# One graph-attention, linear-attention and expert layer: the step list runs inside the projections, and the combine becomes one pipeline

## The edit

- The step list has no block of its own any more. VectorE works on it in 13 portions after the tiles 6 to 18 of the projections, TensorE turns its columns between tiles, and SyncE stores it among the tiles.
- The projections add the query embedding to the transposed rows on ScalarE, so that the products that spread it as a bias are gone; they store the mix's queries undivided, and a new table `xs` with the normed rows and the input rows, both with their biases already added by GpSimd.
- The sums of the edge loop are cleared during the projections, and its constants are set there; for the first three chunks GpSimd's gathers go at most three groups ahead.
- The combine multiplies the queries with a block-diagonal context that carries the denominators as extra columns, divides on VectorE, turns messages and mix together, and multiplies with `Wo` and `WP`. The first norm, the second norm and the gate follow inside the same loop, one, two and three chunks of five tiles behind.

```diff
...
+                h = i % 2
                 sp.wait_ge(s_kvb, 2 * i + 2)
-                sp.dma_start(d["kv"][i * P:(i + 1) * P, :], kvb[:, h, :]).then_inc(s_kv[h], 16)
-            each_tile(sp, store)
+                sp.dma_start(d["kv"][i * P:(i + 1) * P, :], kvb[:, h, :]).then_inc(s_out[h], 16)
+                sp.wait_ge(s_xb, 2 * i + 2)
+                sp.dma_start(d["xs"][i * P:(i + 1) * P, :], xs[:, h, :, :].rearrange("p a c -> p (a c)")).then_inc(s_out[h], 16)
+                sp.wait_ge(s_qb, i + 1)
+                sp.dma_start(d["qt"][:, :, i * P:(i + 1) * P].rearrange("a p n -> p a n"), qtb[:, h, :, :]).then_inc(s_out[h], 16)
+                if i == STEPS_AT + 3:
+                    step_rows()
+                if i == STEPS_AT + 13:
+                    step_breaks()
...
+            def residual_rows(i, h):
+                pool.wait_ge(s_xn, i + 1)
+                wait(pool, s_out[h], (i - h) * 24)
+                pool.tensor_tensor(xs[:, h, 0, :], xnb[:, i % 3, :], T["rb"][:, 0, :], ALU.add).then_inc(s_xb, 1)
+                pool.tensor_tensor(xs[:, h, 1, :], X[:, i, :], T["rb"][:, 1, :], ALU.add).then_inc(s_xb, 1)
...
                 q.close()
                 pool.tensor_copy(part(2), qf[:, h, :]).then_inc(s_q3, 1)
-            each_tile(pool, split)
+            residual_rows(0, 0)
+            for i in range(NT):
+                if i + 1 < NT:
+                    residual_rows(i + 1, (i + 1) % 2)
+                split(i, i % 2)
...
+                if i == 3:
+                    edge_constants()
+                if STEPS_AT <= i <= STEPS_AT + 6 + Q:
+                    steps(i - STEPS_AT)
+            v.wait_ge(s_ctx, NT)
+            q(v.tensor_copy(T["CTX"][:, :, :], ps_c[:, 0:2 * CW].rearrange("p (a c) -> p a c", a=2)))
...
-                wait(a, s_mm, i)
-                a.copy(xnT[:, h, :, :], ps_t[:, :, :]).then_inc(s_tc, 1)
+                wait(a, s_mm, i - 1)
+                for k in range(2):
+                    a.activation(enT[:, h, k, :], turned[:, k, :], ACT.Identity, bias=T["qe"][:, k:k + 1]).then_inc(s_te, 1)
+                a.copy(xnT[:, h, :, :], turned[:, :, :]).then_inc(s_tc, 1)
 
...
-                    for k in range(2):
-                        pe.matmul(ps_n[:, h, b, 0:c1 - c0], xnT[:, h, k, :], W[:, k, c0:c1], start=(k == 0), stop=(k == 1))
+                for k in range(2):
+                    pe.matmul(ps_n[:, h, 0, :], enT[:, h, k, :], W[:, k, 0:512], start=(k == 0), stop=(k == 1))
+                for k in range(2):
+                    pe.matmul(ps_n[:, h, 1, 0:C], enT[:, h, k, :], W[:, k, 512:768], start=(k == 0), stop=(k == 1))
+                if i == 0:
+                    pe.wait_ge(s_wm, 32)
+                for k in range(2):
+                    pe.matmul(ps_n[:, h, 1, C:2 * C], xnT[:, h, k, :], W[:, k, 768:1024], start=(k == 0), stop=(k == 1), skip_group_check=True)
+                for k in range(2):
+                    pe.matmul(ps_n[:, h, 2, 0:C], xnT[:, h, k, :], W[:, k, 1024:1280], start=(k == 0), stop=(k == 1))
...
+            pe.wait_ge(s_wg, 16 * 5)
             for i in range(NT):
+                if STEPS_AT + 4 <= i < STEPS_AT + 4 + Q:
+                    turn_steps(i - STEPS_AT - 4, i)
                 if i + 1 < NT:
                     turn(i + 1, (i + 1) % 2)
                 project(i, i % 2)
...
-def phase_steps(nc, sem, T, d, s_eg):
...
-            pool.memset(ACC[:, :], 0.0).then_inc(s_zero, 1)
             for c in range(NCH):
                 pool.wait_ge(s_ix, c + 1)
                 for g in range(CG):
+                    if c < KR:
+                        wait(pool, s_ku, c * CG + g - AHEAD + 1)
                     wait(pool, s_o, (c - KR) * CP + 2 * g + 2)
...
-                sp.dma_start(QT[:, :, n0:n1], d["qt"][:, :, n0:n1].rearrange("a p n -> p a n")).then_inc(s_qr[c], 16)
+                sp.dma_start(QT[:, :, n0:n1], d["qt"][:, :, n0:n1].rearrange("a p n -> p a n")).then_inc(s_xr[c], 16)
+                for n, t in enumerate((Y, X)):
+                    sp.dma_start(chunk(t, c), d["xs"][n0:n1, n * C:(n + 1) * C].rearrange("(t p) c -> p t c", p=P)).then_inc(s_xr[c], 16)
             nodes(0)
...
+            def scale_mix(i):
+
+                v.wait_ge(s_am, i + 1)
+                wait(v, s_t, i - 1)
+                rd = T["rd"][:, i % 2, :]
+                q(v.reciprocal(rd.rearrange("p (a h) -> p a h", a=2), ps_a[:, i % 2, 0:264].rearrange("p (x h) -> p x h", h=4)[:, ::65, :]))
+                v.scalar_tensor_tensor(out=AT[:, i % 2, :].rearrange("p (h d) -> p h d", d=MD), in0=rd.unsqueeze(2).broadcast_to([P, MH, MD]), scalar=1.0e6,
+                                       in1=ps_a[:, i % 2, 4:4 + C].rearrange("p (h d) -> p h d", d=MD), op0=ALU.min, op1=ALU.mult).then_inc(s_as, 1)
+
...
+            scale_mix(0)
+            for c in range(NC_ + 2):
                 for k in range(CT_):
-                    head(c * CT_ + k)
-                    if k == 0 and c >= 1:
+                    i = c * CT_ + k
+                    if i + 1 < NT:
+                        scale_mix(i + 1)
+                    if k == 0 and 1 <= c <= NC_:
                         variance(c - 1)
-                    if k == 1 and c + 1 < NC_:
+                    if k == 1 and 1 <= c <= NC_:
+                        inverse_deviation(c - 1)
+                    if k == 1 and c >= 2:
+                        residual(c - 2)
+                    if k == 2 and c >= 2:
+                        variance(c - 2)
+                    if k == 2 and c + 1 < NC_:
                         messages(c + 1)
-                    if k == 3 and c >= 1:
-                        inverse_deviation(c - 1)
-            variance(NC_ - 1)
-            inverse_deviation(NC_ - 1)
...
-                    for i in tiles(c - 1):
...
+                            deviation(c - 1)
+                        if k == 1:
+                            a.wait_ge(s_rc, len(norms))
+                        if 1 <= k <= 3:
+                            for t in ((0, 1), (2, 3), (4,))[k - 1]:
+                                scale_row((c - 1) * CT_ + t)
+                    if 2 <= c < NC_ + 2:
+                        if k == 2:
+                            deviation(c - 2)
+                        if k == 3:
+                            a.wait_ge(s_rc, len(norms))
+                        if k >= 3:
+                            for t in ((0, 1), (2, 3, 4))[k - 3]:
+                                second_norm((c - 2) * CT_ + t)
+                    if i >= GL:
+                        gate_turned(i - GL)
             a.wait_ge(s_sq, len(norms) + 1)
             a.activation(T["LG"][:, :, :], T["LG"][:, :, :], ACT.Exp).then_inc(s_a, 1)
...
+            def mix(i):
+                pe.wait_ge(s_xr[i // CT_], 48)
+                wait(pe, s_as, i - 1)
+                for a in range(2):
+                    m = pe.matmul(ps_a[:, i % 2, a * 132:(a + 1) * 132], QT[:, a, i * P:(i + 1) * P], MB[:, a, :], start=True, stop=True)
+                m.then_inc(s_am, 1)
+
+            def turn(i):
+                pe.wait_ge(s_ms, i // CT_ + 1)
+                pe.wait_ge(s_as, i + 1)
+                wait(pe, s_tc, i - 1)
                 for k in range(2):
-                    m = pe.transpose(ps_t2[:, n % 2, k * P:(k + 1) * P], rows[:, k * P:(k + 1) * P], T["ident"][:, :])
+                    pe.transpose(ps_t2[:, i % 2, k * P:(k + 1) * P], VB[:, i, k * P:(k + 1) * P], T["ident"][:, :])
+                for k in range(2):
+                    m = pe.transpose(ps_t2[:, i % 2, C + k * P:C + (k + 1) * P], AT[:, i % 2, k * P:(k + 1) * P], T["ident"][:, :])
                 m.then_inc(s_t, 1)
 
+            def product(i):
+                pe.wait_ge(s_tc, i + 1)
+                wait(pe, s_q, i - 1)
+                for n, w in enumerate(("Wo", "WP")):
+                    for k in range(2):
+                        m = pe.matmul(ps_y[:, i % 2, n * C:(n + 1) * C], mT[:, i % 2, 2 * n + k, :], T[w][:, k, :], start=(k == 0), stop=(k == 1))
+                m.then_inc(s_pr, 1)
...
-                        m = pe.matmul(T["ps_s2"][:, i * NEXP:(i + 1) * NEXP], mT[:, n % 2, k, :], T["GW"][:, k, :],
-                                      start=(k == 0), stop=(k == 1))
-                m.then_inc(s_pr, 1)
-                if n + 1 == NT:
-                    turn(n + 1)
+            pe.wait_ge(s_wo, 16)
+            pe.wait_ge(s_wp, 16)
+            for i in range(NT + GL):
+                if i + 2 < NT:
+                    mix(i + 2)
+                if i + 1 < NT:
+                    turn(i + 1)
+                if i >= GL:
+                    gate_turn(i - GL)
+                if i < NT:
+                    product(i)
+                if i == GL:
...
```

More of the change, by code:

```diff
@@ L40 @@
 RGR = KR * CG
+AHEAD = 3
 A = C + H
@@ L90, in load_values, with phase_project @@
                                                     skip_runtime_bounds_check_because="the step list holds node blocks only")[1]
```

(221 more changed lines are left out.)

476 lines of the change are left out of this document (165 added, 311 removed).

## The program it belongs to

```python
xn = layernorm(x)
# gnn: 4 heads of 64
enh = xn + 0.1 * query_emb
Q, K, V = enh @ Wq + bq, enh @ Wk + bk, enh @ Wv + bv
scores = sum(Q[dst] * (K[src] + 0.2 * rel_w[edge_type])) / 8      # per head
w = segment_softmax(scores, dst)
agg = segment_sum(w * V[src], dst)
msgs = where(deg > 0, agg, V)
gnn = layernorm(msgs @ Wo + bo + xn) * gamma + beta
# mix: linear attention, 8 heads of 32, over all nodes
q, k, v = elu(xn @ Wq.T) + 1, elu(xn @ Wk.T) + 1, xn @ Wv.T
context = k.T @ v                                                  # per head
attn = (q @ context) / max(q @ sum(k), 1e-6)
mix = attn @ Wproj.T + bproj
x = x + gnn + mix
# ffn: 8 experts, top 2
xf = layernorm(x)
probs = softmax(xf @ gate_w + gate_b)
x = x + sum(probs[e] * (gelu(xf @ W1[e] + b1[e]) @ W2[e] + b2[e]) for e in top2)
```

## Baseline

| | before |
|---|---|
| time, median of 3 | 1477.87 us (1474.3 to 1478.89) |
| the profiled execution | 1476.36 us, span 1474.6 us |
| busy: PE, DVE, ACT, POOL | 1154.0, 983.3, 813.5, 706.4 us |
| projections, with their loads | 0 to about 184 us |
| step list and mix matrices, with their stores | about 184 to 250 us |
| edge loop | about 250 to 1002 us |
| combine | about 1002 to 1165 us |
| its first pass (heads) | about 1038 to 1113 us |

### Its profile

How to read it: one execution, slowest core, us unless ns; L and a number is a source line. 1 busy time by engine, 2 the same in 40 slices (tenths; PEclk the granted TensorE clock), 3 DMA queues, 4 the chain that set the end, 5 groups by cost and what they waited for, 6 DMA issues and landing times. The chain is left out here.

```text
span 1474.6 us, 26337 instructions
## 1 busy us (share of the span) xinstructions
PE 1154.0 (78%) x7207; PEld 872.6 (59%) x7208; DVE 983.3 (67%) x2208; ACT 813.5 (55%) x2887; POOL 706.4 (48%) x785
## 2 busy tenths in 40 slices
PE   6999971588888888888888888871766479999960
PEld 3566671356666666666666666640655359999950
DVE  3555352699999999999999999921689651212115
ACT  1333201047787878787878777783323127676740
POOL 1344400777666666666666666304052065454520
PEclk9999955579999999999999999986886589999985
DMA  6111105788777777777777777408001452222218
GB/s 168 40 44 50 44 26 134 226 243 225 216 210 215 212 215 211 214 214 210 217 207 214 209 217 211 134 1 274 17 0 54 148 163 69 67 68 68 68 43 260
DMA packets 120618, 214.81 MB, mean 146 GB/s; under 512 B 22854, under 2 KB 78672, under 8 KB 120504
## 3 DMA queue, kind: packets, MB, share of 16 engines
q0 software_dynamic: 43456, 138.49, 33.2%
q1 hardware_dynamic: 77048, 74.94, 16.8%
HBM read 187.52 MB, written 25.84 MB: 145 GB/s over the span
## 5 line engine op out<-in xcount | busy, mean ns | idle before, releaser
L584 POOL DMA_INDIRECT KV<-kv,ixs x464 | 452.1, 974 | 229.7 <-issue 115.6
L599 ACT ACTIVATE KV<-KV,WS 128x65 f32<-128x65 f32 x1856 | 469.4, 336 | 20.0 <-ACT RR L625 16.9
L688 PE MATMUL ps_o<-KV,PM 128*128 128x260 f32 x928 | 256.8, 400 | 17.1 <-DVE PM L796 8.1
L672 PE MATMUL ps_qe<-Q,PT 128*128 x1392 | 201.3, 285 | 6.6 <-DVE KV L785 6.6
L688 PEld LDWEIGHTS ps_o<-KV,PM 128*128 128x128 f32 x928 | 161.0, 193 | 63.5 <-issue 30.1
L672 PEld LDWEIGHTS ps_qe<-Q,PT 128*128 128x128 bf16 x1392 | 139.8, 101 | 56.7 <-issue 9.3
L694 PE MATMUL ps_o<-ACC,ident 128*128 x464 | 155.6, 417 | 0.3 <-DVE ACC L806 0.3
L663 PE MATMUL ps_u<-rel,OT 64*128 64x64 bf16 x1392 | 62.6, 194 | 109.2 <-DVE OT L768 96.9
L785 DVE TENSOR_TENSOR KV<-KV,ps_qe 128x512 f32<-128x512 f32 x232 | 147.3, 672 | 0.3
L791 DVE TENSOR_REDUCE S<-KV 128x16 f32<-128x1024 f32 x116 | 141.5, 1220 | 7.3 <-DVE CR L834 0.2
L778 DVE TENSOR_TENSOR KV<-KV,ps_u 128x1024 f32<-128x1024 f32 x116 | 139.7, 1204 | 9.0 <-DMA KV<-kv,ixs 9.0
(11 more groups left out here) (309 smaller groups left out, 1621.7 us busy)
## 6 DMA issues: line engine op xcount, KB each, us to landing
dlb<-dl_rows SPq DMA_DIRECT2D x116, 128.0 KB
W<-in_f_W_dram SPq DMA_DIRECT2D x16, 512.0 KB, 6.1
tyb<-ty_rows SPq DMA_DIRECT2D x116, 64.0 KB
KV<-kv,ixs POOLq DMA_INDIRECT x464
kv<-kvb SPq DMA_DIRECT2D x25, 258.0 KB, 2.4
X<-in_x_dram SPq DMA_DIRECT2D x10, 640.0 KB, 10.5
YF<-ytab SPq DMA_DIRECT2D x8, 640.0 KB, 8.9
VB<-kv SPq DMA_DIRECT2D x5, 650.0 KB, 8.8
```

The lines of the kernel that those rows point to most:

```text
L584: pool.indirect_dma_start(kv[:, c % KR, n, :], None, d["kv"], bass.IndirectOffsetOnAxis(ap=T["ixs"][:, c % KR, n:n + 1], axis=0)).then_inc ...
L599: m = a.activation(part, part, ACT.Copy, scale=W[:, c % 2, s * H + h:s * H + h + 1])
L672: m = pe.matmul(T["ps_qe"][:, p % 3, k, :], T["PT"][:, h, (p % 2 * 2 + k) * P:(p % 2 * 2 + k + 1) * P], T["Q3"][:, bass.ds(at + n * C, C)] ...
L688: m = pe.matmul(T["ps_o"][:, p % 2, 0:A], PM[:, p % 2, k, :], kv[:, c % KR, 2 * x + k, C:KVW], start=(k == 0), stop=False)
```

## On the chip

Change in run time: -3.9%.

The changed kernel takes 1416.88 us (median of 4, 1413.7 to 1425.89); its ratio to the kernel before is 0.9609, with a 95% interval of 0.9583 to 0.9635, or about 58 us less. The profiled executions, whose spans are 1474.6 and 1411.7 us, are laid side by side by the barriers between the blocks (the first issues behind each in the timelines).

| stage | before, us | after, us | difference |
|---|---|---|---|
| up to the edge loop | 255.1 | 199.5 | -55.6 |
| edge loop | 746.3 | 740.1 | -6.2 |
| combine | 162.4 | 161.5 | -0.9 |
| of it, up to the first head | 39.2 | 16.6 | -22.6 |
| of it, first to last head | 71.0 | 103.9 | +32.9 |

A forecast was written before the change was run, and what follows sets the result against it. The front was taken as bound by order, not work, and the combine by a ring per tile. Minus 75 us in front plus 23 in the combine made about minus 50: 1428 us, range 1398 to 1458.

The forecast's parts named there:

- minus 75 us ahead of the edge loop: Front, up to the edge loop: step list hidden among tiles, bias products gone, loop set-up shorter; minus 75 us.
- plus 23 us in the combine: Combine: expected loss, 186 us against 163, since the heads of successive tiles would not overlap.
- about 8 were forecast: Front: bias products, 7.6 us of TensorE, leave it; perhaps 8 us with the shorter wait for weights.
- the block's 66 us: Between projections and edge loop: step list and stores hide among tiles, so the edge loop starts about 66 us earlier.
- The extra stores of a tile: Projections: extra stores of 645 KB a tile, claimed to hide among the tiles.
- what the break rows cost the tiles: Front: 1.9 MB of break rows may hold tile stores back, about 5 us against the gain.
- The edge loop was to stay: Edge loop: itself unchanged; 6 us from its set-up were counted in the front.
- The ring in the combine: Combine heads: scaled mix, transposes, products, head without overlap, about 5.4 us a tile; 25 take 135 us.
- 10 us more for the norms' work: Combine: lateness of chunk work, about 10 us on top of the 135 us of rings.
- The strongest rival: Combine clock at half, 3 us more a tile, and half the step list exposed: 1490 us; slower given 0.05.
- near the forecast (13): Combine, start: 13 us of the 186 us sum.
- 18 us of drain: Combine, drain: 18 us of the 186 us sum, with selection 10 us counted separately.

## Looking back

### Why the prediction landed near, with two terms off in opposite directions

The forecast was 1428 us (1398 to 1458), as minus 75 us ahead of the edge loop, nothing in it, and plus 23 us in the combine. Measured are 1416.9 us; the stages moved by minus 55.6, minus 6.2 and minus 0.9 us. Direction and total came out near; the front, in which the edge loop's set-up had been counted, gained 13 us less than forecast, and the combine lost 24 us less. The two errors offset each other in part: that the total came within 11 us is partly luck.

**The main cause: the front of the kernel is 56 us shorter, in two parts of similar size.** The edge loop starts at 199.5 us instead of 255.1. Hiding the step list and its stores among the tiles gives 24 us: with them put back behind the last tile the kernel took 1440.9 us instead of 1416.9, and the edge loop began 24.3 us later. The other 31 us are there even then. By the traces 9 us of them come from the first tile, which ends sooner without the products that spread the query as a bias (about 8 were forecast), and 21 us from the block between the projections and the edge loop, which no longer divides the mix's queries and stores them; neither was put back alone. The forecast took the block's 66 us as a whole and did not part the two. It also read the block as TensorE idling for VectorE. At its start it was the other way round: in the kernel before, VectorE waited 11.7 us for the list's turned columns, behind products for the denominators that took TensorE 21.4 us. The extra stores of a tile, put at 645 KB, are 384 KB by the profile's page (256 of rows, 128 of queries); 642 KB is all that a tile stores. No term of the sum hung on that.

**The step that failed in the front: what the break rows cost the tiles.** The break rows are the largest part of the step list; their stores were to hold the tiles' stores back for 5 us. Measured is a wait of 21.5 us, because the stores ran at 95 GB/s with the DMA engines busy to 0.27, while SyncE, which issues the tiles' stores too, was held for 24.8 us. With the same stores, and those of the links and first columns behind them, made from 128 rows instead of 116, SyncE was held for 7.9 us, the wait fell to 6.25 us, and the kernel took 1407.6 us, 9 to 12 less than the changed one. What remains of the wait goes with a late landing of the last of these stores: with the step list put back behind the tiles, the edge loop began 9 us after the last of them was issued, with the DMA engines busy to 0.03. The cause of that stays open. The trace of the kernel before had the sign of it: the same stores kept SyncE for as long there (214.2 to 238.5 us), at 91 to 94 GB/s. The Trainium skill, DMA: Bandwidth & Descriptors, section on why a DMA increments its semaphore by 16, says that a transfer uses the largest number of engines up to 16 that divides the slowest dimension of both its sides, which is 4 for 116 and 16 for 128; by that rule, the trace agrees (0.27 against 1.00 of the engines).

**The edge loop was to stay, and became 6.2 us shorter.** The first gather is issued 0.7 us after the loop's start instead of 5.7, since the clear of the sums (5.5 us of GpSimd) is no longer ahead of it. The forecast had counted this in the front. Whether holding back the first gathers adds anything was not tried.

**The ring in the combine is real, and was mis-sized.** The transposes of the next tile stand ahead of this tile's products and need a scaled mix that stands behind the previous head. So the forecast was that scaled mix, transposes, products and head follow one another without overlap, 5.4 us a tile, with 10 us more for the norms' work between them: 145 us for the heads. The trace shows that order tile by tile, at 4.33 us, 104 us for all. With the mix scaled one tile further ahead the heads ran at 3.25 us a tile and the kernel took 1392.4 us, 24 less: so the ring bound them. Its terms were too large. The products took 1.9 us, not 2.3. Part of that is the clock: the same sum of busy times is 2.1 us here, at a granted clock of 0.98 from 956 to 1060 us, and was 2.3 in heads at 0.92. The rest is overlap: the two groups of 1.03 us start 0.86 us apart. The transposes hold the products back by 0.5 us, not 0.9. VectorE's head and scaled mix took 1.65 us together, not 1.95, since instructions of 0.42 us follow each other every 0.33 us. And most of the norms' work fits into VectorE's wait for the products: 4.33 us a tile against 4.14 in the tile shown is about 5 us in all, not 10. The strongest rival, a clock at half through the heads, did not happen.

**The ends of the combine.** Before the first head the wait fell from 39 to 17 us, near the forecast (13). In the kernel before, by the trace, the first products waited for ScalarE's copy of the turned messages, which stood behind its norms of all 25 tiles and so behind the last load of input rows (1036.4 us); the changed kernel loads rows that are normed already, chunk by chunk. No run tried this alone. Behind the last head 18 us of drain were forecast and 32 passed until the selection starts: the gate trails the heads by 15 tiles, and each gate left over is a chain of transposes, ScalarE's copy and two products of 8 columns, 2.01 us at a granted clock of 0.51. So the heads lost 33 us, the start gave back 23 and the end 11. This is why the combine's new pipeline moved the time by only 1 us.

### What to carry to other kernels

When two engines hand a tile to and fro, write down for each the order of its instructions, and look whether any instruction that starts the next tile stands behind one that ends this one; if so, the period is the sum of both engines' parts, as in the 4.14 us here, and doing the first step one tile earlier opens it (4.33 to 3.25 us a tile here). Price a ring by the distance of starts, not by the lengths of instructions, and at the clock of a stretch that is as busy as the new one. Price stores by the rate that the same stores show in the trace, not by their bytes, add the time until they land, and before hiding them ask what is queued behind them.

### What was not expected of the hardware

A VectorE cast of 25 elements took 6.51 us while GpSimd cleared the sums, and ended with that clear (timeline; the instruction of the same size behind it took 0.66):

```profile
15.48 6.51 DVE L287 CAST mask<-node_i 128x25 f32<-128x25 int32 x1
22.03 0.66 DVE L288 TENSOR_SCALAR mask<-mask 128x25 f32<-128x25 f32 x1
```

```profile
16.42 5.54 POOL L187 MEMSET ACC<- 128x6500 f32 x1
```

It stands ahead of the first tile's evacuation at 23.5 us. In the three other kernels of the experiments the same cast took 0.18 us; there the next VectorE instruction or the one behind it was held, for 6.5 to 6.8 us, and each time until the clear ended (22.8 to 23.1 us). In the combine a VectorE product of 5 elements took 2.29 us, in place of 0.17, beside GpSimd's sums. The Trainium skill, GPSIMD Engine Reference, Specifications, lists GpSimd's SBUF interfaces as shared with VectorE, with contention for VectorE's two-port modes or two SBUF inputs; by that, the trace agrees for the product, which has two such inputs; which of the two cases the cast is, with its one input, no run here shows. What these waits cost the kernel was not tried.
